# Pre-norm block-masked product: output tile 1 multiplied beside tile 0 while the activations land

**Trace summary.** How to read it: one execution, slowest core, us unless ns; L and a number is a source line. 1 busy time by engine, 2 the same in 40 slices (tenths; PEclk the granted TensorE clock), 3 DMA queues, 4 the chain that set the end, 5 groups by cost and what they waited for, 6 DMA issues and landing times.

```text
span 1023.1 us, 15370 instructions; the slowest of 8 cores (1020.7 to 1023.1 us)
## 1 busy us (share of the span) xinstructions
PE 970.5 (95%) x6684; PEld 628.3 (61%) x6684; DVE 430.3 (42%) x488; ACT 74.7 (7%) x79; POOL 85.0 (8%) x125
## 2 busy tenths in 40 slices
PE   0757999999999999999999999999999999999998
PEld 0224666666666666666666666666666666666665
DVE  3005766666556755676524322222222212221223
ACT  1650100000000000000002000000000000000000
POOL 7001111100110011000000000000000000000000
PEclk9898999999999999999999999999999999999999
DMA  9999999999999999999558377655665566556611
GB/s 142 169 162 168 171 172 168 167 169 147 147 146 145 148 144 146 147 147 143 84 73 124 53 134 123 101 106 106 122 109 102 103 121 117 97 103 118 120 46 42
DMA packets 36739, 129.22 MB, mean 126 GB/s; under 512 B 2496, under 2 KB 2880, under 8 KB 36672
## 3 DMA queue, kind: packets, MB, share of 16 engines
q0 software_dynamic: 31632, 111.16, 73.2%
q1 hardware_dynamic: 5040, 17.08, 4.2%
HBM read 222.60 MB, written 16.78 MB: 234 GB/s over the span
## 4 chain that ended last, share of the span: by engine, by line
PE 91%; another core or an unknown queue 5%; DMA 2%; DVE 1%; issue 1%; POOL 0%; ACT 0%; DVEq 0%; ACTq 0%; POOLq 0%
PE pslot L464 87%; DMA W<-w_in 2%; PE pslot L591 1%; PE pslot L616 1%; PE pstat L483 1%; DVE W L303 0%; PE pmisc L477 0%; DVE MK L274 0%; DVE W L291 0%; PE pstat L509 0%; DVE uu__52 L338 0%; DVE MK L263 0%; DVE MK L275 0%; POOL MK L171 0%
## 5 line engine op out<-in xcount | busy, mean ns | idle before, releaser
L464 PE MATMUL pslot<-X,W 128*128 128x342 bf16 x6144 | 921.6, 309 | 16.1 <-DMA X<-xt_in 13.8
L464 PEld LDWEIGHTS pslot<-X,W 128*128 128x128 bf16 x6144 | 596.3, 98 | 329.4 <-issue 28.4
L437 DVE SCALAR_TENSOR_TENSOR uu__52<-nbc,pslot,X 128x1024 f32<-128x1024 f32 x31 | 40.0, 1290 | 313.3 <-PE pslot L591 313.3
L338 DVE SCALAR_TENSOR_TENSOR uu__52<-nbc,pslot,X 128x1024 f32<-128x1024 f32 x32 | 41.3, 1290 | 123.5 <-PE pslot L464 117.8
L303 DVE TENSOR_TENSOR W<-W,mb 128x4096 bf16<-128x4096 bf16 x30 | 68.8, 2293 | 7.7 <-DVE mb L300 5.0
L243 ACT ACTIVATE sq<-X 128x1024 bf16<-128x1024 bf16 x32 | 33.8, 1057 | 414.0 <-DVE X L344 414.0
L209 POOL DMA_DIRECT2D W<-w_in x32 | 22.8, 714 | 444.2 <-PE pslot L591 389.1
L171 POOL DMA_DIRECT2D MK<-mk_in x31 | 22.4, 722 | 345.9 <-DVE ms L269 285.2
L443 DVE SCALAR_TENSOR_TENSOR X<-tt__51,cst,uu__52 128x1024 f32<-128x1024 f32 x31 | 39.8, 1284 | 5.1 <-DVE tt__51 L439 4.7
L263 DVE TENSOR_TENSOR MK<-MK 128x2048 bf16<-128x2048 bf16 x31 | 37.8, 1219 | 8.0 <-DMA MK<-mk_in 8.0
L340 DVE TENSOR_TENSOR tt__51<-pslot,rbc 128x1026 f32<-128x1026 f32 x32 | 39.3, 1227 | 3.3
(11 more groups left out here) (101 smaller groups left out, 155.2 us busy)
## 6 DMA issues: line engine op xcount, KB each, us to landing
W<-w_in POOLq DMA_DIRECT2D x62, 1024.0 KB, 12.9
MK<-mk_in POOLq DMA_DIRECT2D x31, 1024.0 KB, 11.9
yt_out<-X SPq DMA_DIRECT2D x31, 512.0 KB, 8.3
X<-xt_in POOLq DMA_DIRECT2D x16, 512.0 KB, 38.6
W<-w_in POOLq DMA_DIRECT2D x8, 256.0 KB, 70.5
MK<-mk_in POOLq DMA_DIRECT2D x2, 512.0 KB, 60.7
W<-a_in POOLq DMA_DIRECT2D x1, 1024.0 KB, 10.2
X<-b_in POOLq DMA_DIRECT2D x1, 1024.0 KB, 16.7
```

Of the source, the lines that this page charges most:

```text
L338: own(v.scalar_tensor_tensor(uu_[:, 0:T], nbc[:, 0:T], colsum(slot), X[:, n, 0:T], op0=ALU.mult, op1=ALU.add))
L437: own(v.scalar_tensor_tensor(uu_[:, 0:T], nbc[:, 0:T], colsum(slot), X1[:, n, 0:T], op0=ALU.mult, op1=ALU.add))
L464: ins = t.matmul(piece(slot, c), lhs(i, kt), src[:, kt, PC * c:PC * (c + 1)], start=start, stop=stop, skip_group_check=True)
```

**Starting point.**

| what | before |
|---|---|
| time, median of 3 runs (lowest to highest) | 1025.84 us (1025.14 to 1025.93) |
| profiled execution, its own time | 1024.66 us |
| its span on the slowest core | 1023.1 us |
| TensorE matmul busy | 970.5 us (95%) |
| VectorE busy | 430.3 us (42%) |
| ScalarE busy | 74.7 us (7%) |
| chain that ended last | 91% TensorE |
| TensorE idle in the product line, waiting for activations | 13.8 us |

**Task.**

```python
def layernorm(x):                        # no scale, no shift
    return (x - mean(x)) / sqrt(var(x) + 1e-5)
# x: 8192 tokens x 4096, fp32; all weights fp32, mask int32
block_mask = mask.reshape(128, 32, 128, 32).sum(axis=(1, 3)) > 0
w_masked = weight * repeat_32x32(block_mask)
x = x + layernorm(x) @ w_masked.T                              # first product
h = layernorm(x)
combine = top2_softmax(h @ W_router.T)                         # 8 experts
x = x + h @ W_base.T + b_base + lora(h, A, B, combine) * 2     # second product
```

**Modification.**

`NXA = 6`: after six chunks of activations the mask and the weights of tile 1 are loaded, then the other ten chunks. TensorE multiplies tile 1 beside tile 0 from there, catching up the first twelve k-tiles first. ScalarE copies both finished PSUM slots raw, in fp32, to staging space in the still empty part of X1, and VectorE evicts tiles 0 and 1 from there. Tiles 2 and 3 are masked by quarters, the mask of tile 2 comes in halves, and the turning and broadcasting of the factors lies between the k-tiles of tile 2. Every eviction now adds the mean's term first, `(psum + colsum*(-mean))*rstd + X`, so the one PSUM operation frees the slot; the last tile's pieces take three operations each in place of two. The memset of the two ones columns of X1 moves behind the evictions of tiles 0 and 1. In the diff, "..." stands for what is left out.

```diff
+NXA = 6
...
         ssb = [ln1f[:, 0:512], ln2f[:, 0:512]]
+        st = [x1flat[:, (17 + 2 * i) * TC:(19 + 2 * i) * TC].bitcast(F32) for i in range(2)]
         bdf, idf = cst[:, 0:128], cst[:, 128:256]
...
 
-            load_mask(0)
-            load_w1(0)
-            for c in range(NXC):
-                load_x(c)
-            for n in (1, 2):
-                if n == 1:
-                    for h in range(2):
-                        half = slice(2048 * h, 2048 * (h + 1))
-                        g.dma_start(MK[:, 1, half], mk_in[1, :, half], max_dma_last_dim=8192).then_inc(sMh[h], 16)
-                else:
-                    load_mask(n)
+            def load_quarters(n):
                 for q in range(4):
...
                                 max_dma_last_dim=8192).then_inc(sWq[n - 1][q], 16)
-            for n in range(3, NT):
+
+            load_mask(0)
+            load_w1(0)
+            for c in range(NXA):
+                load_x(c)
+            load_mask(1)
+            load_quarters(1)
+            for c in range(NXA, NXC):
+                load_x(c)
+            g.wait_ge(sRed, 1)
+            for h in range(2):
+                half = slice(2048 * h, 2048 * (h + 1))
+                g.dma_start(MK[:, 0, half], mk_in[2, :, half], max_dma_last_dim=8192).then_inc(sMh[h], 16)
+            load_quarters(2)
+            load_mask(3)
+            load_quarters(3)
+            for n in range(4, NT):
                 load_mask(n)
...
 
+            def stage(n):
+                a.wait_ge(sP, n + 1)
+                a.activation(as3(st[n]), pieces3(n), AF.Copy).then_inc(sEv, 1)
+
             def deviation(r):
...
             sums_out(0)
+            stage(0)
             deviation(0)
+            stage(1)
             copy_factors(0)
...
                     v.wait_ge(sMk, 1)
-                own(v.tensor_single_scalar(mb[:, n % 2, :], (psl[1][:, 1024:1152] if n == 1 else pM[:, 0:128]),
-                                           0.0, op=ALU.is_gt))
+                elif n == 3:
+                    v.wait_ge(sMq, 4)
+                own(v.tensor_single_scalar(mb[:, n % 2, :], pM[:, 0:128], 0.0, op=ALU.is_gt))
 
...
                 slot = n % 2
-                v.wait_ge(sP, n + 1)
+                v.wait_ge(sEv if n < 2 else sP, n + 1)
                 if n >= 1:
                     v.wait_ge(sX1, n)
-                own(v.scalar_tensor_tensor(uu_[:, 0:T], nbc[:, 0:T], colsum(slot), X[:, n, 0:T],
-                                           op0=ALU.mult, op1=ALU.add))
-                v.tensor_tensor(as3(tt_[:]), pieces3(slot), as3(rbc[:]), op=ALU.mult).then_inc(sEv, 1)
+                if n < 2:
+                    own(v.scalar_tensor_tensor(tt_[:, 0:T], nbc[:, 0:T], st[n][:, T:T + 1], st[n][:, 0:T],
+                                               op0=ALU.mult, op1=ALU.add))
+                else:
+                    v.scalar_tensor_tensor(as3(tt_[:]), as3(nbc[:]), colsum(slot), pieces3(slot),
+                                           op0=ALU.mult, op1=ALU.add).then_inc(sEv, 1)
+                    v.wait_ge(sEv, n + 1)
+                own(v.tensor_tensor(uu_[:, 0:T], tt_[:, 0:T], rbc[:, 0:T], op=ALU.mult))
 
             def evict1_sum(n):
-                v.wait_ge(sEv, n + 1)
-                v.tensor_tensor(X1[:, n, 0:T], tt_[:, 0:T], uu_[:, 0:T], op=ALU.add).then_inc(sX1, 1)
+                v.tensor_tensor(X1[:, n, 0:T], uu_[:, 0:T], X[:, n, 0:T], op=ALU.add).then_inc(sX1, 1)
 
...
             v.memset(rbc[:], 0.0)
-            v.memset(X[:, :, T:TC], 1.0)
-            own(v.memset(X1[:, :, T:TC], 1.0))
+            v.memset(nbc[:], 0.0)
+            own(v.memset(X[:, :, T:TC], 1.0))
             v.wait_ge(sCst, 16)
...
             mask_weights(0)
+            reduce_mask(1)
+            compare_quarters(1)
+            mask_quarters(1, (0, 1, 2, 3))
             reduce_half(0)
...
             reduce_half(1)
-            v.tensor_tensor(ms[:, 1, :], MK[:, 1, 0:128], MK[:, 1, 2048:2176], op=ALU.add).then_inc(sRed, 1)
-            compare_quarters(1)
-            mask_quarters(1, (0,))
+            v.wait_ge(sBd, 1)
+            v.tensor_tensor(ms[:, 0, :], MK[:, 0, 0:128], MK[:, 0, 2048:2176], op=ALU.add).then_inc(sRed, 1)
+            compare_quarters(2)
+            mask_quarters(2, (0,))
             factors(0)
-            mask_quarters(1, (1, 2, 3))
+            mask_quarters(2, (1, 2, 3))
             factor_rows(0)
...
             evict1_psum(0)
-            reduce_mask(2)
-            compare_quarters(2)
-            mask_quarters(2, (0, 1, 2, 3))
             evict1_sum(0)
+            reduce_mask(3)
+            compare_quarters(3)
+            mask_quarters(3, (0, 1, 2, 3))
             evict1_psum(1)
             evict1_sum(1)
-            reduce_mask(3)
-            for n in range(2, NT + 1):
-                if n >= 3:
+            own(v.memset(X1[:, :, T:TC], 1.0))
+            evict1_psum(2)
+            evict1_sum(2)
+            reduce_mask(4)
+            for n in range(3, NT + 1):
+                if n >= 4:
                     evict1_psum(n - 1)
...
                     v.wait_ge(sHw, 1)
-                own(v.scalar_tensor_tensor(uu_[:, 0:T], nbc[:, 0:T], colsum(slot), X1[:, n, 0:T],
-                                           op0=ALU.mult, op1=ALU.add))
-                v.tensor_tensor(as3(tt_[:]), pieces3(slot), as3(rbc[:]), op=ALU.mult).then_inc(sFe, 1)
+                v.scalar_tensor_tensor(as3(tt_[:]), as3(nbc[:]), colsum(slot), pieces3(slot),
+                                       op0=ALU.mult, op1=ALU.add).then_inc(sFe, 1)
                 v.wait_ge(sFe, n + 1)
+                own(v.tensor_tensor(uu_[:, 0:T], tt_[:, 0:T], rbc[:, 0:T], op=ALU.mult))
                 if n >= NST:
                     v.wait_ge(sSt[n % NST], 16 * (n // NST))
-                v.scalar_tensor_tensor(yst[n % NST][:, 0:T], tt_[:, 0:T], bias[:, n:n + 1], uu_[:, 0:T],
+                v.scalar_tensor_tensor(yst[n % NST][:, 0:T], uu_[:, 0:T], bias[:, n:n + 1], X1[:, n, 0:T],
                                        op0=ALU.add, op1=ALU.add).then_inc(sY, 1)
...
             v.wait_ge(sY, n)
-            own(v.scalar_tensor_tensor(uu_[:, 0:T], nbc[:, 0:T], colsum(slot), X1[:, n, 0:T],
-                                       op0=ALU.mult, op1=ALU.add))
             for i, (c, lo, hi) in enumerate(((2, 684, 1024), (0, 0, 342), (1, 342, 684))):
                 v.wait_ge(sF, NT + i)
-                own(v.tensor_tensor(tt_[:, lo:hi], piece(slot, c)[:, 0:hi - lo], rbc[:, lo:hi], op=ALU.mult))
-                v.scalar_tensor_tensor(yst[n % NST][:, lo:hi], tt_[:, lo:hi], bias[:, n:n + 1], uu_[:, lo:hi],
+                if i == 0:
+                    own(v.tensor_copy(qr[:, 0:1], colsum(slot)))
+                own(v.scalar_tensor_tensor(tt_[:, lo:hi], nbc[:, lo:hi], qr[:, 0:1], piece(slot, c)[:, 0:hi - lo],
+                                           op0=ALU.mult, op1=ALU.add))
+                own(v.tensor_tensor(uu_[:, lo:hi], tt_[:, lo:hi], rbc[:, lo:hi], op=ALU.mult))
+                v.scalar_tensor_tensor(yst[n % NST][:, lo:hi], uu_[:, lo:hi], bias[:, n:n + 1], X1[:, n, lo:hi],
                                        op0=ALU.add, op1=ALU.add).then_inc(sY, 1)
...
                     t.wait_ge(sMk, 1)
-                elif n in (2, 3):
+                elif n in (2, 3, 4):
                     t.wait_ge(sMq, 4 * (n - 1))
-                elif n >= 4:
-                    t.wait_ge(sMk, n - 2)
-
-                t.matmul(psl[1][:, 1024:1152] if n == 1 else pM[:, 0:128], bdb[:], ms[:, n % 2, :],
-                         start=True, stop=True, skip_group_check=True).then_inc(sBd, 1)
+                elif n >= 5:
+                    t.wait_ge(sMk, n - 3)
+                t.matmul(pM[:, 0:128], bdb[:], ms[:, n % 2, :], start=True, stop=True,
+                         skip_group_check=True).then_inc(sBd, 1)
 
...
             t.wait_ge(sMk, 1)
+            def first_tile(n, kt):
+                return mm3(n, n, kt, X, kt == 0, kt == NT - 1)
+
             for c in range(NXC):
+                if c == NXA:
+                    block_sums(1)
+                    for kt in range(2 * NXA):
+                        if kt % 8 == 0:
+                            t.wait_ge(sMq, kt // 8 + 1)
+                        first_tile(1, kt)
                 t.wait_ge(sX[c], 16)
                 for kt in (2 * c, 2 * c + 1):
-                    ins = mm3(0, 0, kt, X, kt == 0, kt == NT - 1)
+                    ins = first_tile(0, kt)
                 if c == NXC - 1:
                     ins.then_inc(sP, 1)
+                if c >= NXA:
+                    for kt in (2 * c, 2 * c + 1):
+                        if kt % 8 == 0:
+                            t.wait_ge(sMq, kt // 8 + 1)
+                        ins = first_tile(1, kt)
+                    if c == NXC - 1:
+                        ins.then_inc(sP, 1)
                 for kt in (2 * c, 2 * c + 1):
...
             turn_stats(0)
```

(55 more changed lines are left out.)

**After the run.** New time over old: 1.0051, so slower.

The changed kernel takes 1030.83 us (median of 6 runs) against 1025.49 us before (median of 6 beside them): 5.3 us more, a ratio of 1.0051 with a 95% interval of 1.0038 to 1.0065. A few executions fell into a slower state, with a lower granted clock on one half of the chip; the medians here include them (without its one, the changed kernel's is 1030.67 us), the ratios and intervals do not. The profiled execution took 1030.42 us, its slowest core 1028.9 us.

What follows compares the result with a forecast made beforehand. It took transfers (about 171 GB/s) as the bound until tile 2 starts, then TensorE. Tile 2's lead of 7.2 us mostly goes back; tile 4 starts 2.4 us later, plus 0.6 and 0.3: +3.3, 1029.1 us, range 1026.0 to 1031.8.

Steps and rivals of the forecast that it cites:

- the first term: Start of tile 2: tile 1's 2 MB ahead of the last activations take 12.4 us, moving the first stage's ending to about 94.3.
- the sum: Whole kernel: 2.4 us at tile 4's start, 0.6 at the end and 0.3 for the activations' sums, together +3.3 us.
- From tile 2's start to tile 3's: Tile 2, which carries the factors: tile 3 starts some 21.4 us after it, at 115.7.
- the late block sum in tile 3: Tile 3: block sum ready after some 13.2 us, though TensorE reaches it at 10.8; tile 4 starts 2.4 us later.
- the extra operation on the last piece: End of the kernel: the last piece's extra operation adds 0.6 us.
- a later end of the activations' sums: Activations' sums: they end slightly later, which adds 0.3 us.
- The way to the other side: Tiles 2 and 3: TensorE keeps its clock, quick evictions spare the stall; ends near 1023.5 us; faster by over 0.2% 0.12.
- the prediction's own terms: Tile 2's first 21 matmuls at 148 ns give back 2.5 us; sparing tile 3's stall avoids tile 4's 2.4 us delay.

**Why the prediction was right, and where its sum was short.**

The prediction said slower by 3.3 us, 1029.1; measured are 1030.8 us against 1025.5, slower by 5.3. The direction, the place and the mechanism held; one term was too small, and one was left out.

**The main cause.** VectorE folds the masks of the tiles 3 and 4 behind evictions that are needed later than the masks; without the folded mask TensorE cannot form the block sum by which that tile's weights are masked. Tiles 0 and 1 had been staged, so that their PSUM slots were free; still the eviction of tile 0, three operations of 1.2 to 1.3 us, stood ahead of mask 3, and the evictions of the tiles 1 and 2 ahead of mask 4. On the slowest core TensorE stood idle for 2.75 us and for 2.35 us, and then ran 96 matmuls in 15.91 us instead of 14.26. With the fold of mask 3 moved ahead of tile 0's eviction the kernel took 1028.3 us, with that of mask 4 moved ahead of tile 2's as well 1024.9 us, against 1030.8 us as changed. The kernel before took 1025.2 us beside them: with both folds moved no difference from it is left (0.9997, interval 0.9987 to 1.0007).

**Why the idea itself brings nothing.** The prediction held that the bytes ahead of tile 2's weights are the same in both orders, so that tile 1 beside tile 0 fills waits for the transfers but pushes the last activations back. So it is. With tile 1's mask and weights ahead of the last activations, the tile that carries the factors starts at 95.3 us instead of 81.7, on the mean of the cores; with these transfers left out, and tile 1's matmuls still done, it starts at 81.5 us, and the kernel takes 1016.5 us; TensorE just kept up there, on four cores without a wait for any of the last nine chunks. The transfers of one tile cost 13.8 us, its 96 matmuls at full clock 14.3 us (14.26): one is paid for the other.

**Where the first term was short.** The delay of tile 2's start was put at 12.4 us, 2 MB (2.1 million bytes) at the 171 GB/s of one stretch of 20 us; that quotient is 12.3. It was 13.5 us, which is 155 GB/s (13.8 and 14.0 us in the two runs that only move folds behind that point). One good stretch was taken for the rate of the stage: from 4 us to just behind the activations the kernel before moved 163 GB/s on its slowest core and the changed one 162, by which it would be 12.9 us. The rest is open; from 34 to 54 us, where these bytes passed, core 0 moved 158 and 160 GB/s, but core 7 156 and 175. The term lacked 1.1 us of the 2.0 us that the sum lacked.

**What the sum had left out.** It counted the waits for the late block sums but not what follows them. Behind the second wait the granted clock was 0.62 of full speed for 3 us and 0.82 for the next 3, that is, part of the time at 1.2 GHz; the cost is 15.91 less 14.26, 1.65 us. TensorE's clock fell behind a wait of 2.35 us that ended a stretch of work at full clock. The Trainium skill, "TensorE: Matmul & The Clock Gate", Part 1, calls the throttled state the default one, which activity releases; the trace agrees at tile 2, where the clock is 0.50 during the wait and at the start (92 to 99 us) and 1.00 from 102 us.

**What held.** From tile 2's start to tile 3's 21.4 us were forecast and 21.0 measured on the slowest core; the late block sum in tile 3 was put at 2.4 us and is 2.35; the extra operation on the last piece was put at 0.6 us: from the end of the last matmul to the end of VectorE's last operation it was 1.31 us before and is 1.97 us. The 0.3 us for a later end of the activations' sums did not come: from the last chunk's first matmul to the last statistics matmul's end it is 2.5 us in both. With 1.1 and 1.65 us added, and 0.3 and 0.4 taken off, the sum of 3.3 becomes 5.35 us; measured are 5.3. That it closes so well is partly luck: the 1.1 us come from a mean over the cores and the rest from the slowest core, whose tile 2 started 14.3 us later than tile 1 on the slowest core before.

**The way to the other side** was that TensorE, busier while the activations land, would keep its clock into tile 2, and that evictions from staging would be quick enough to spare the stall in tile 3; by the prediction's own terms (2.5 and 2.4 us less) that ends near 1024.2 us, not at the 1023.5 it gave. The clock was not kept: on the slowest core TensorE still waits 4.65 us and 1.48 us between the activations and tile 2, for the mask and the first quarter, and the first 24 matmuls took 5.71 us, 238 ns each.

Nor did the staging make the evictions quick: the first operation takes 1.29 us from the staged copy in SBUF and 1.29 us from PSUM. For the operations with two tensors, the Trainium skill, "VectorE: DVE Perf Modes", "The perf-mode tier table", puts one in fp32 and one with a PSUM operand on the same lowest speed, and the trace agrees: 1.23 us out of PSUM in the kernel before, 1.22 to 1.23 us out of SBUF in the changed one. The formula for an fp32 addition that the Trainium skill gives on the same page, section "The TRN2 errata", makes it, as an estimate, 1.22 us for 1024 columns.

What stays open: why the delay of tile 2's start is longer than the rate of the stage makes it, and whether the 0.97 us that remained with both folds moved can be had by a finer order; no run was made for either.

**What to carry to other kernels.**

Work that is put beside a stage bound by transfers is not free if its own operands are transferred in that stage: compare the time of its bytes with the time of its matmuls, here 13.8 against 14.3 us, before anything is built. When a staging copy takes the urgency from an eviction, look at which engine's queue the eviction still stands in, and put what another engine waits for (here the mask folds) ahead of it. Price a new wait of TensorE with the slower matmuls behind it, not by its length alone.

**What the runs showed of the hardware that was not expected.**

Behind a wait of TensorE of 2.35 to 2.75 us inside steady work the granted clock fell to 1.2 GHz, but not behind every such wait. In the changed kernel five cores ran on at full clock after the first wait of 2.75 us and slowed after the second of 2.35 us (96 matmuls in 15.91 us). Three slowed after the first: their next 72 matmuls took 12.1 to 12.5 us, where 10.7 would do at the pitch of 14.26 us for 96. The window right behind that wait on one of them, core 1, shows the half clock (0.50):

```profile
115.50:118.00 2.50, 2.30 (x9) 1.30 (x10) 1.68 (x4) 0.00 (x0) 1.43 (x2) 0.50 1.04 182
```

On those three the second wait was shorter, 0.9 to 1.3 us, because TensorE came to it later, and the 96 matmuls behind it took 14.26 us. The other runs repeat it. With the fold of mask 3 moved, the wait of 2.35 us was the only one left, and all eight cores slowed behind it (96 matmuls in 15.76 to 15.91 us). With tile 1's transfers left out, two cores slowed after the first wait and six after the second. With both folds moved, one wait of 0.97 us was left, and no core slowed behind it (69 matmuls in 10.29 us). So every core with these waits slowed once and none twice, and the fall cost 1.4 to 1.8 us each time.

In the changed kernel's profiled execution the cores end up to 4.5 us apart (1024.4 to 1028.9 us). Between those two cores 2.0 us of it are there at tile 2's start (94.2 and 96.3 us); 2.3 more come between there and the block sum in tile 4, a second wait shorter by 1.4 us and first 24 matmuls shorter by 0.7 us among them.
